# Transposing the attention probabilities and V by DMA instead of on TensorE, in a layer of FFN, attention and FFN

## Chip, cores and metric

The kernel runs on all 8 cores of one Trainium2 chip. Each core computes one of the 8 batch elements, with no traffic between cores. The metric is the device time of one execution in microseconds, taken from the slowest core.

## What is computed

One layer of the "macaron" kind on x of shape (8, 2048, 1024): half a mixture-of-experts FFN, then causal attention with 16 heads whose queries and keys are each as wide as the model (1024) and whose values are 64 wide, then the other half FFN.

```python
x = x + 0.5 * ffn(layernorm(x), controller, f1, bias, f2)
x = x + attn(layernorm(x), Wkqv, bkqv, Wp, bp)
x = x + 0.5 * ffn(layernorm(x), controller, f1, bias, f2)

def attn(x, Wkqv, bkqv, Wp, bp):          # D = 1024, N = 2048, 16 heads
    y = einsum('bnd,hde->bhne', x, Wkqv) + bkqv
    k, q, v = y[..., :D], y[..., D:2*D], y[..., 2*D:]      # v: 64 columns
    A = einsum('bhnd,bhmd->bhnm', q, k) / sqrt(D)
    A = softmax(where(lower_triangle, A, -inf))
    sa = einsum('bhnm,bhmd->bnhd', A, v).reshape(b, N, D)
    return sa @ Wp + bp
```

The change lies in `attn` alone, between the softmax and the product with v.

## The kernel before

The program has four stages, one after the other on each core: the first FFN, the attention heads, the output projection (`wp`), the second FFN. Each stage waits for the one before. Instructions are put on the five engine queues by a small scheduler, `sch.emit(engine, function, waits, inc)`. Each engine executes its queue in the order written. There are five semaphores: sT counts finished TensorE groups, sV VectorE, sS ScalarE, sIO DMAs of the SP queue and sW DMAs of the GpSimd queue (16 for each DMA). A wait on sIO or sW is always made against everything issued on that queue so far.

The attention stage is a Python loop over 16 heads, written out in full. For a head h:

- Projection (L629 to L690). Five weight slices `wsl` come in by GpSimd DMA (L623), each as soon as the slice of the head before has been used. TensorE forms K, Q (8 tiles of 128 features x 2048 tokens each) and V (64 features x 2048 tokens) from the normalised input (L646). VectorE evicts K (L658) into `Kb`, ScalarE evicts Q (L669) into `Qb`, VectorE evicts V (L681) into `Vfm`, partitions 0 to 63.
- V by tokens (L695 to L709). V must have tokens on partitions for the product with P. Sixteen 128x128 TensorE transposes against `ident`, in four groups (L697), go to the PSUM tile `psT`, and four VectorE copies (L702) take the 64 wanted columns of each into `Vtm`. `psT_group` alternates between two halves of `psT`.
- Sixteen blocks of 128 queries (loop over qb, L711). Block qb has qb + 1 key tiles of 128 (the causal mask leaves the rest out). Its steps are: scores on TensorE (L726, 8 x 1 to 4 matmuls of up to 512 columns); the mask added on the diagonal tile by VectorE (L738); the row maximum (L744, L748); Exp on ScalarE into `Pst` with row sums (L757); sum and reciprocal (L768, L773); P scaled by VectorE (L778); P transposed tile by tile on TensorE (L788) and copied to `PTs` by VectorE in groups of four (L793); the product of `Vtm` and `PTs` (L809, qb + 1 matmuls of 128 columns); its eviction by ScalarE into `sa` (L817).

`Pst`, `PTs` and the PSUM banks alternate between even and odd blocks, so two blocks could be in flight. But TensorE's queue holds for each block scores, transposes, product, and then the scores of the next block. Exp of block qb waits for the transposes of block qb - 2 (`tr_done`), which have read the same `Pst`; the transposes wait for the product of block qb - 2 (`av_done`), which has read the same `PTs`. SP's queue carries no DMA in this stage.

Of the kernel before, what the change touches and what calls it, by code (L numbers as in the profile page):

```python
# [8 lines left out]
BF16 = mybir.dt.bfloat16  # L9
# [90 lines left out]
def build_program(stop_after=None, p1_tiles=NT, cut="full", p2_heads=H):  # L100
    nc = bass.Bass("TRN2", target_bir_lowering=False,
                   detect_race_conditions=RACE_CHECK[0])
# [21 lines left out]
    sch = Sched()  # L124
    stk = contextlib.ExitStack()
    with stk:
# [3 lines left out]
        ident = stk.enter_context(nc.sbuf_tensor("ident", [128, 128], BF16))  # L130
# [8 lines left out]
        psT = stk.enter_context(nc.psum_tensor("psT", [128, 2048], BF16))  # L139
# [451 lines left out]
        with p2:  # L591
            Qb = p2.enter_context(nc.sbuf_tensor("Qb", [128, 16384], BF16))
            Kb = p2.enter_context(nc.sbuf_tensor("Kb", [128, 16384], BF16))
            Vfm = p2.enter_context(nc.sbuf_tensor("Vfm", [128, 2048], BF16))
            Vtm = p2.enter_context(nc.sbuf_tensor("Vtm", [128, 1024], BF16))
            Pst = [p2.enter_context(nc.sbuf_tensor(f"Pst{i}", [128, 2048], BF16))
                   for i in range(2)]
            PTs2 = [p2.enter_context(nc.sbuf_tensor(f"PTs{i}", [128, 2048], BF16))
# [7 lines left out]
            SET = {0: [0, 1, 2, 3], 1: [3, 4, 5, 0]}  # L606
            bankS = {b: m1["sS"] for b in range(6)}
            bankV = {b: m1["sV"] for b in range(6)}
            g_consumed = {}
            exp_piece = {}  # L610
            o_evac = {}
            av_done = {}
# [2 lines left out]
            for h in range(p2_heads):  # L615
# [13 lines left out]
                for g in range(5):  # L629
                    g0, gw = GROUPS[g]  # L630
                    for jj in range(max(1, gw // 128)):
                        j = (g0 // 128) + jj
                        ofw = min(128, gw - 128 * jj)
                        for ts in range(4):
# [21 lines left out]
                            if j <= 7:  # L656
                                sch.emit("vector",
                                         lambda e, j=j, ts=ts, h=h: e.tensor_scalar_add(  # L658
                                             Kb[:, 2048 * j + 512 * ts:
                                                2048 * j + 512 * (ts + 1)],  # L660
                                             bank(ts),
                                             bkqv_sb[:, 17 * h + j: 17 * h + j + 1]),
                                         waits=[("sT", mmj), ("sV", v_init)],
                                         inc="sV")
                                ev[(j, ts)] = ("sV", sch.cnt["sV"])
                                bankV[ts] = sch.cnt["sV"]
                            elif j <= 15:
                                sch.emit("scalar",
                                         lambda e, j=j, ts=ts, h=h: e.activation(  # L669
                                             Qb[:, 2048 * (j - 8) + 512 * ts:  # L670
                                                2048 * (j - 8) + 512 * (ts + 1)],
                                             bank(ts), AF.Identity,
                                             bias=bkqvq_sb[:, 17 * h + j: 17 * h + j + 1],
                                             scale=1.0 / 32.0),
                                         waits=[("sT", mmj), ("sV", v_init)],
                                         inc="sS")
                                ev[(j, ts)] = ("sS", sch.cnt["sS"])
                                bankS[ts] = sch.cnt["sS"]
                            else:
                                sch.emit("vector",  # L680
                                         lambda e, ts=ts, h=h: e.tensor_scalar_add(  # L681
                                             Vfm[0:64, 512 * ts: 512 * (ts + 1)],
                                             psF[0:64, 512 * ts: 512 * ts + 512],
                                             bkqv_sb[0:64, 17 * h + 16: 17 * h + 17]),
                                         waits=[("sT", mmj), ("sV", v_init)],
                                         inc="sV")
                                ev[(j, ts)] = ("sV", sch.cnt["sV"])
                                bankV[ts] = sch.cnt["sV"]
# [3 lines left out]
                kq_v = max([v for (s_, v) in ev.values() if s_ == "sV"], default=0)  # L692
                vfm_done = max(ev[(16, ts)][1] for ts in range(4))

                for vg in range(4):  # L695
                    tiles = [
                        (lambda e, col, i2=4 * vg + q: e.transpose(  # L697
                            psT[:, col: col + 128],
                            Vfm[:, 128 * i2: 128 * (i2 + 1)], ident[:]))
                        for q in range(4)]  # L700
                    psT_group(tiles,
                              lambda e, col, vg=vg: e.tensor_copy(  # L702
                                  Vtm[:, 256 * vg: 256 * (vg + 1)].rearrange(
                                      "p (s v) -> p s v", s=4),
                                  psT[:, col: col + 512].rearrange(
                                      "p (s v) -> p s v", s=4)[:, :, 0:64]),
                              waits_extra=[("sV", vfm_done),
                                           ("sT", av_done.get((h - 1, 15), 0))])
                vtm_done = sch.cnt["sV"]  # L709

                for qb in range(16):  # L711
                    par = qb % 2
# [41 lines left out]
                    for i in order:  # L754
# [5 lines left out]
                                     bias=stat[:, 26 + par: 27 + par],  # L760
                                     accum_out=smx[:, 4 * par + i: 4 * par + i + 1]),
                                 waits=[("sV", mxd),
                                        ("sT", tr_done.get((h, qb - 2), 0))],
                                 inc="sS")
                        exp_piece[(h, qb, i)] = sch.cnt["sS"]
                        bankS[st[i]] = sch.cnt["sS"]
# [15 lines left out]
                    nrm = sch.cnt["sV"]  # L782
                    ntile = qb + 1
                    PTs = PTs2[par]
                    for tg in range((ntile + 3) // 4):
                        cnt4 = min(4, ntile - 4 * tg)
                        tiles = [
                            (lambda e, col, i2=4 * tg + q, par=par: e.transpose(  # L788
                                psT[:, col: col + 128],
                                Pst[par][:, 128 * i2: 128 * (i2 + 1)], ident[:]))  # L790
                            for q in range(cnt4)]
                        psT_group(tiles,
                                  lambda e, col, tg=tg, cnt4=cnt4, PTs=PTs: e.tensor_copy(  # L793
                                      PTs[:, 512 * tg: 512 * tg + 128 * cnt4],
                                      psT[:, col: col + 128 * cnt4]),
                                  waits_extra=[("sV", nrm),
                                               ("sT", av_done.get(
                                                   (h, qb - 2),
                                                   av_done.get((h - 1, 15), 0)))])
                    tr_done[(h, qb)] = sch.cnt["sT"]  # L800
                    ptv = sch.cnt["sV"]
                    ob = st[1]
                    for i2 in range(ntile):
                        w = []
                        if i2 == 0:
                            w = [("sV", max(ptv, vtm_done)),
                                 ("sS", bankS[ob]), ("sV", bankV[ob])]
                        sch.emit("tensor",
                                 lambda e, i2=i2, ob=ob, ntile=ntile, PTs=PTs: e.matmul(  # L809
                                     psF[0:64, 512 * ob: 512 * ob + 128],  # L810
                                     Vtm[:, 64 * i2: 64 * (i2 + 1)],
                                     PTs[:, 128 * i2: 128 * (i2 + 1)],
                                     start=(i2 == 0), stop=(i2 == ntile - 1)),
                                 waits=w, inc="sT" if i2 == ntile - 1 else None)
# [173 lines left out]
```

How the kernel before makes its waits and increments, by code:

```python
            def runner(engobj, items=items):  # L71
                for wl, fn, post in items:
                    for s, v in wl:
                        engobj.wait_ge(s, v)
                    if fn is not None:
                        inst = fn(engobj)
                        if post is not None:
                            inst.then_inc(post[0], post[1])
```

## Time and profile before

| | |
|---|---|
| two timed runs | 8627.35 and 9016.79 us, median 8822.07 us |
| profiled execution | 8544.42 us, span 8542.9 us on core 7 |
| spans of the 8 cores in it | 8511.2 to 8542.9 us, mean granted TensorE clock 0.778 to 0.781 |
| TensorE, VectorE, ScalarE busy | 62%, 22%, 15% of the span |
| attention stage | roughly 1700 to 7300 us in full slices; one head takes about 355 us |

The profile is one execution, seen on its slowest core. "Idle before" in a row is the time in which the engine had nothing to do before that instruction, with what released it. The granted clock is given as a share of 2.4 GHz. A DMA's time to landing runs from its issue to the moment its data has arrived. The chain is followed back from the last instruction to what released each step.

### The profile page before, as it was taken

To read this page: it belongs to the slowest core of one execution; us is meant where nothing else is said; L and a number is where in the kernel's file an instruction comes from. 1 tells how busy PE (TensorE), PEld (TensorE's weight loads), DVE (VectorE), ACT (ScalarE), POOL (GpSimd) and SP (SyncE) were. 2 spreads that over 40 slices of the span, in tenths; PEclk is the share of its full clock that TensorE was granted. 3 is DMA by queue.
4 is the path that set the end of the run, shared out by engine and by line. 5 is a ranking of instruction groups with operands and counts; after the bars stand their busy time and mean duration, and the time that the engine had idled before them with its cause. 6 is when DMAs were issued, how large, how long until landed. Compare 5 with 4: busy or idle time off the path is not lost.

```text
span 8542.9 us, 68729 instructions; the slowest of 8 cores (8511.2 to 8542.9 us)
## 1 busy us (share of the span) xinstructions
PE 5336.1 (62%) x24192; PEld 2467.5 (29%) x24192; DVE 1917.6 (22%) x4042; ACT 1239.2 (15%) x2572; POOL 175.5 (2%) x231
## 2 busy tenths in 40 slices
PE   4465466575775767757577576675756754545555
PEld 1122122233332333323333233332333322222222
DVE  2113111222222222222222222222222221210220
ACT  1112111111111111111111111111111111110110
POOL 0000000000000000000000000000000000000000
PEclk9687687787786878878788787886878877777777
DMA  3211213010100101101011010100101003322122
GB/s 73 53 27 37 54 26 51 6 21 1 21 15 6 21 1 21 15 6 21 1 20 15 6 21 4 17 15 6 21 3 18 1 1 107 59 47 36 38 45 42
DMA packets 170432, 213.87 MB, mean 25 GB/s; under 512 B 20816, under 2 KB 154224, under 8 KB 167792
## 3 DMA queue, kind: packets, MB, share of 16 engines
q0 software_dynamic: 154192, 155.24, 12.5%
q1 hardware_dynamic: 15904, 54.25, 1.7%
q8 instruction: 200, 3.28, 0.2%
q14 instruction: 136, 1.11, 0.0%
HBM read 339.49 MB, written 25.17 MB: 43 GB/s over the span
## 4 chain that ended last, share of the span: by engine, by line
PE 60%; DVE 15%; DMA 11%; issue 7%; ACT 6%; DVEq 1%; ACTq 0%; POOLq 0%; SPq 0%
PE psF L646 22%; PE psF L726 16%; PE psF L415 8%; ACT Pst L757 5%; PE psF L379 5%; DVE stat L744 5%; DMA f2b<-f 4%; DMA f2a<-f 3%; PE psF L809 3%; DVE PTs L793 2%; PE psT L788 2%; DVE Pst L778 2%; DVEq L74 1%; PE psF L336 1%; DMA f1b<-f 1%
## 5 line engine op out<-in xcount | busy, mean ns | idle before, releaser
L646 PE MATMUL psF<-ln_fm,wsl 128*128 128x512 bf16 x8704 | 1905.0, 382 | 42.3 <-DMA wsl<-wkqv 42.3
L726 PE MATMUL psF<-Kb,Qb 128*128 128x512 bf16 (+3 forms) x5120 | 1363.4, 439 | 0.0
L788 PE MATMUL psT<-ident,Pst 128*128 128x128 bf16 x2176 | 296.3, 300 | 1601.0 <-DVE Pst L778 1557.0
L646 PEld LDWEIGHTS psF<-ln_fm,wsl 128*128 128x128 bf16 x8704 | 860.9, 99 | 1081.6 <-issue 80.0
L726 PEld LDWEIGHTS psF<-Kb,Qb 128*128 128x128 bf16 x5120 | 569.7, 119 | 718.9 <-issue 461.4
L757 ACT ACTIVATE Pst<-psF,stat 128x512 bf16<-128x512 f32 (+3 forms) x640 | 399.0, 623 | 2117.5 <-DVE stat L748 2080.6
L788 PEld LDWEIGHTS psT<-ident,Pst 128*128 128x128 bf16 x2176 | 198.2, 130 | 1752.4 <-issue 1752.4
L415 PE MATMUL psF<-mhb,f2b 128*128 128x512 bf16 x1024 | 343.3, 511 | 336.0 <-DMA f2b<-f 328.0
L669 ACT ACTIVATE Qb<-psF,bkqvq_sb 128x512 bf16<-128x512 f32 x512 | 351.9, 687 | 1386.6 <-PE psF L646 1386.5
L415 PE MATMUL psF<-mha,f2a 128*128 128x512 bf16 x1024 | 342.3, 510 | 329.3 <-DMA f2a<-f 321.4
L658 DVE TENSOR_SCALAR Kb<-psF,bkqv_sb 128x512 bf16<-128x512 f32 x512 | 384.5, 751 | 611.7 <-PE psF L646 611.7
L738 DVE TENSOR_TENSOR psF<-psF,mneg 128x128 f32<-128x128 f32 x256 | 76.7, 300 | 1688.2 <-PE psF L726 1685.7
L809 PE MATMUL psF<-PTs,Vtm 128*64 128x128 bf16 x2176 | 277.8, 310 | 219.5 <-DVE PTs L793 219.5
L744 DVE TENSOR_REDUCE stat<-psF 128x1 f32<-128x512 f32 (+3 forms) x640 | 391.5, 612 | 71.7 <-DVE psF L738 7.4
L793 DVE COPY PTs<-psT 128x512 bf16<-128x512 bf16 (+3 forms) x640 | 246.3, 385 | 313.8 <-PE psT L788 277.1
L809 PEld LDWEIGHTS psF<-PTs,Vtm 128*64 128x64 bf16 x2176 | 224.7, 168 | 274.9 <-issue 274.9
L415 PEld LDWEIGHTS psF<-mhb,f2b 128*128 128x128 bf16 x1024 | 122.9, 124 | 556.3 <-issue 513.6
L415 PEld LDWEIGHTS psF<-mha,f2a 128*128 128x128 bf16 x1024 | 122.5, 124 | 549.1 <-issue 506.4
L681 DVE TENSOR_SCALAR Vfm<-psF,bkqv_sb 64x512 bf16<-64x512 f32 x64 | 47.5, 743 | 948.8 <-PE psF L646 948.8
L379 PE MATMUL psF<-lfb,f1b 128*128 128x512 bf16 x1024 | 250.8, 389 | 13.2 <-DMA f2b<-f 13.2
L817 ACT ACTIVATE sa<-psF 64x128 bf16<-64x128 f32 x256 | 69.2, 270 | 1248.2 <-PE psF L809 1248.2
L379 PE MATMUL psF<-lfa,f1a 128*128 128x512 bf16 x1024 | 247.3, 385 | 0.0
(106 smaller groups left out, 2237.7 us busy)
## 6 DMA issues: line engine op xcount, KB each, us to landing
wsl<-wkqv POOLq DMA_DIRECT2D x64, 1024.0 KB, 8.6
f2a<-f POOLq DMA_DIRECT2D x64, 512.0 KB, 5.4
f2b<-f POOLq DMA_DIRECT2D x64, 512.0 KB, 5.4
f1a<-f POOLq DMA_DIRECT2D x8, 1024.0 KB, 11.3
xta<-x SPq DMA_DIRECT2D x4, 2048.0 KB, 8.5
xs<-xta SPq DMA_DIRECT2D x4, 2048.0 KB, 7.6
x1t<-xs SPq DMA_DIRECT2D x4, 2048.0 KB, 8.1
xs<-x1t SPq DMA_DIRECT2D x4, 2048.0 KB, 6.6
```

The source lines that it names most:

```text
L379: sch.emit("tensor", lambda e, j=j, c=c, hb=hb: e.matmul(bank(hb), f1_sb[:, 4096 * c + 128 * j: 4096 * c + 128 * (j + 1)], lnfm[:, 512 * c ...
L415: sch.emit("tensor", lambda e, k=k, dbl=dbl, gu=gu: e.matmul(bank(dbl), f2sl[gu % 3][:, 512 * (k % 4) + 128 * dbl: 512 * (k % 4) + 128 * ( ...
L646: outap=outap, ts=ts: e.matmul(outap, wsl[g][:, gw * c + 128 * jj: gw * c + 128 * jj + ofw], ln2_fm[:, 2048 * c + 512 * ts: 2048 * c + 512 ...
L658: lambda e, j=j, ts=ts, h=h: e.tensor_scalar_add(Kb[:, 2048 * j + 512 * ts: 2048 * j + 512 * (ts + 1)], bank(ts), bkqv_sb[:, 17 * h + j: 1 ...
L669: lambda e, j=j, ts=ts, h=h: e.activation(Qb[:, 2048 * (j - 8) + 512 * ts: 2048 * (j - 8) + 512 * (ts + 1)], bank(ts), AF.Identity, bias=b ...
L726: lambda e, c=c, i=i, kw=kw, st=st, qb=qb: e.matmul(bank(st[i], kw), Qb[:, 2048 * c + 128 * qb: 2048 * c + 128 * (qb + 1)], Kb[:, 2048 * c ...
L744: sch.emit("vector", lambda e, i=i, kw=kw, st=st: e.reduce_max(stat[:, 20 + i: 21 + i], bank(st[i], kw), AX), waits=[("sV", sch.cnt["sV"]) ...
L757: lambda e, i=i, kw=kw, st=st, par=par: e.activation(Pst[par][:, 512 * i: 512 * i + kw], bank(st[i], kw), AF.Exp, bias=stat[:, 26 + par: 2 ...
L778: sch.emit("vector", lambda e, par=par, W=W: e.tensor_scalar_mul(Pst[par][:, 0:W], Pst[par][:, 0:W], smx[:, 12 + 2 * par: 13 + 2 * par]), ...
L788: (lambda e, col, i2=4 * tg + q, par=par: e.transpose(psT[:, col: col + 128], Pst[par][:, 128 * i2: 128 * (i2 + 1)], ident[:]))
L793: lambda e, col, tg=tg, cnt4=cnt4, PTs=PTs: e.tensor_copy(PTs[:, 512 * tg: 512 * tg + 128 * cnt4], psT[:, col: col + 128 * cnt4]),
L809: lambda e, i2=i2, ob=ob, ntile=ntile, PTs=PTs: e.matmul(psF[0:64, 512 * ob: 512 * ob + 128], Vtm[:, 64 * i2: 64 * (i2 + 1)], PTs[:, 128 * ...
```

## The change

The TensorE transposes of V and of P, and the VectorE copies behind them, go. In their place the SP queue issues one DMA transpose from SBUF to SBUF each: `Vfm` to `Vtm` once per head, `Pst` to `PTs` once per block. A DMA transpose takes its source 128 columns at a time and writes each such group transposed.

- `Vtm` doubles in width, since all 128 columns of a transposed tile are kept; the product reads the first 64 of each 128.
- The lower half of `Vfm` is set to zero once, ahead of the loop over heads.
- Each transpose waits for its input (sV), for the product that last read its destination (sT), and for all DMAs issued on SP before (sIO).
- The eviction of V waits for the DMA transpose of V of the head before. Exp of block qb waits on sIO in place of sT. The product with V waits for sIO of its block's transpose in place of sV.

```diff
-            Vtm = p2.enter_context(nc.sbuf_tensor("Vtm", [128, 1024], BF16))
+            Vtm = p2.enter_context(nc.sbuf_tensor("Vtm", [128, 2048], BF16))
...
+            sch.emit("vector", lambda e: e.memset(Vfm[64:128, :], 0.0),
+                     waits=list(entry2), inc="sV")
             g_consumed = {}
+            vt_io_prev = [0]
...
-                                         waits=[("sT", mmj), ("sV", v_init)],
+                                         waits=[("sT", mmj), ("sV", v_init),
+                                                ("sIO", vt_io_prev[0])],
...
-                for vg in range(4):
-                    tiles = [
-                        (lambda e, col, i2=4 * vg + q: e.transpose(
-                            psT[:, col: col + 128],
-                            Vfm[:, 128 * i2: 128 * (i2 + 1)], ident[:]))
-                        for q in range(4)]
-                    psT_group(tiles,
...
-                vtm_done = sch.cnt["sV"]
+                sch.emit("sync", lambda e: e.dma_start_transpose(
+                    Vtm[:].rearrange("p (i q) -> p i q", i=16),
+                    Vfm[:].rearrange("p (i k) -> p i k", i=16)),
+                    waits=[("sV", vfm_done), ("sT", av_done.get((h - 1, 15), 0)),
+                           ("sIO", sch.cnt["sIO"])],
+                    inc="sIO", inc_amt=16)
+                vt_io_prev[0] = sch.cnt["sIO"]
...
                                  waits=[("sV", mxd),
-                                        ("sT", tr_done.get((h, qb - 2), 0))],
+                                        ("sIO", tr_done.get((h, qb - 2), 0))],
...
-                    for tg in range((ntile + 3) // 4):
-                        cnt4 = min(4, ntile - 4 * tg)
-                        tiles = [
-                            (lambda e, col, i2=4 * tg + q, par=par: e.transpose(
...
-                    tr_done[(h, qb)] = sch.cnt["sT"]
-                    ptv = sch.cnt["sV"]
+                    sch.emit("sync", lambda e, par=par, ntile=ntile, PTs=PTs: e.dma_start_transpose(
+                        PTs[:, 0: 128 * ntile].rearrange("p (i q) -> p i q", i=ntile),
+                        Pst[par][:, 0: 128 * ntile].rearrange("p (i k) -> p i k", i=ntile)),
+                        waits=[("sV", nrm),
+                               ("sT", av_done.get((h, qb - 2),
+                                      av_done.get((h - 1, 15), 0))),
+                               ("sIO", sch.cnt["sIO"])],
+                        inc="sIO", inc_amt=16)
+                    pt_io = sch.cnt["sIO"]
+                    tr_done[(h, qb)] = pt_io
...
-                            w = [("sV", max(ptv, vtm_done)),
+                            w = [("sIO", pt_io),
                                  ("sS", bankS[ob]), ("sV", bankV[ob])]
...
-                                     Vtm[:, 64 * i2: 64 * (i2 + 1)],
+                                     Vtm[:, 128 * i2: 128 * i2 + 64],
```

## Rows read from the trace of the kernel before

**Rows 1.** The page: span, busy shares, the chain by engine and line, group L788.

```profile
span 8542.9 us, 68729 instructions; the slowest of 8 cores (8511.2 to 8542.9 us)
PE 5336.1 (62%) x24192; PEld 2467.5 (29%) x24192; DVE 1917.6 (22%) x4042; ACT 1239.2 (15%) x2572; POOL 175.5 (2%) x231
...
PE 60%; DVE 15%; DMA 11%; issue 7%; ACT 6%; DVEq 1%; ACTq 0%; POOLq 0%; SPq 0%
PE psF L646 22%; PE psF L726 16%; PE psF L415 8%; ACT Pst L757 5%; PE psF L379 5%; DVE stat L744 5%; DMA f2b<-f 4%; DMA f2a<-f 3%; PE psF L809 3%; DVE PTs L793 2%; PE psT L788 2%; DVE Pst L778 2%; DVEq L74 1%; PE psF L336 1%; DMA f1b<-f 1%
...
L788 PE MATMUL psT<-ident,Pst 128*128 128x128 bf16 x2176 | 296.3, 300 | 1601.0 <-DVE Pst L778 1557.0
```

**Rows 2.** Stretches: projection, then attention, of one head.

```profile
core 7: us, PE busy (x) PEld busy (x) DVE busy (x) ACT busy (x) POOL busy (x), PEclk, DMA share, GB/s
2818.00:2938.50 120.50, 119.52 (x548) 53.97 (x546) 26.99 (x36) 22.25 (x33) 3.49 (x4) 0.99 0.23 34
2938.50:3173.30 234.80, 120.69 (x609) 62.74 (x610) 61.52 (x164) 32.65 (x95) 0.88 (x1) 0.69 0.01 2
```

**Rows 3.** Timeline, the block with 8 key tiles.

```profile
3010.52 0.30 DVE L738 TENSOR_TENSOR psF<-psF,mneg 128x128 f32<-128x128 f32 x1 [7.25 <-PE psF L726]
...
3015.17 0.49 DVE L778 TENSOR_SCALAR Pst<-Pst,smx 128x1024 bf16<-128x1024 bf16 x1
...
3015.91 1.01 PE L788 MATMUL psT<-ident,Pst 128*128 128x128 bf16 x8 [5.57 <-DVE Pst L778]
3016.67 0.95 DVE L793 COPY PTs<-psT 128x512 bf16<-128x512 bf16 x2 [1.01 <-PE psT L788]
...
3017.87 1.03 PE L809 MATMUL psF<-PTs,Vtm 128*64 128x128 bf16 x8 [0.95 <-DVE PTs L793]
...
3018.84 6.00 PE L726 MATMUL psF<-Kb,Qb 128*128 128x512 bf16 x24
```

**Rows 4.** Timeline, scaling of P and product, one and sixteen tiles.

```profile
2943.36 0.26 DVE L778 TENSOR_SCALAR Pst<-Pst,smx 128x128 bf16<-128x128 bf16 x1
...
2944.52 0.28 PE L809 MATMUL psF<-PTs,Vtm 128*64 128x128 bf16 x1 [0.55 <-DVE PTs L793]
...
3167.15 0.75 DVE L778 TENSOR_SCALAR Pst<-Pst,smx 128x2048 bf16<-128x2048 bf16 x1
...
3171.46 1.88 PE L809 MATMUL psF<-PTs,Vtm 128*64 128x128 bf16 x16 [0.85 <-DVE PTs L793]
```

**Rows 5.** Waits of SP's queue: us in total, times, longest.

```profile
SPq L74 <- PE psF L809: 5750.7, 1, 5750.7
```

**Rows 6.** DMA issues of SP's queue: count, KB each, median us to landing.

```profile
cta<-ctrl SPq DMA_DIRECT2D x1, 512.0 KB, 7.2
...
bkqv_sb<-bkqv_c SPq DMA_DIRECT2D x1, 136.0 KB, 3.1
...
ident<-c_ident SPq DMA_DIRECT2D x1, 32.0 KB, 1.7
...
xs<-x1t SPq DMA_DIRECT2D x4, 2048.0 KB, 6.6
```

**Rows 7.** Timeline of SP, the first two DMAs.

```profile
1.07 0.39 SPq L146 DMA_DIRECT2D ident<-c_ident  x1
2.82 0.34 SPq L146 DMA_DIRECT2D mneg<-c_mneg  x1
```

**Rows 8.** The page, DMA queues: packets, MB, share of 16 engines.

```profile
q0 software_dynamic: 154192, 155.24, 12.5%
```

**Rows 9.** Timeline, last eviction of V and first scores of a head.

```profile
2937.70 0.74 DVE L681 TENSOR_SCALAR Vfm<-psF,bkqv_sb 64x512 bf16<-64x512 f32 x1 [0.99 <-PE psF L646]
...
2940.31 0.61 PE L726 MATMUL psF<-Kb,Qb 128*128 128x128 bf16 x8
```

**Rows 10.** Stretches, 11 tiles: transposes, product and scores, later scores (clock before DMA).

```profile
3066.60:3069.10 2.50, 1.49 (x11) 1.01 (x11) 1.21 (x3) 0.00 (x0) 0.00 (x0) 0.50 0.00 0
3069.20:3073.80 4.60, 4.58 (x19) 2.32 (x20) 0.00 (x0) 0.27 (x1) 0.00 (x0) 0.50 0.00 0
3073.95:3077.50 3.55, 3.55 (x17) 1.47 (x15) 0.00 (x0) 0.00 (x0) 0.00 (x0) 0.99 0.00 0
```

More of the change, by code:

```diff
@@ L693, in build_program @@
                 vfm_done = max(ev[(16, ts)][1] for ts in range(4))
-                for vg in range(4):
-                    tiles = [
-                        (lambda e, col, i2=4 * vg + q: e.transpose(
-                            psT[:, col: col + 128],
-                            Vfm[:, 128 * i2: 128 * (i2 + 1)], ident[:]))
-                        for q in range(4)]
-                    psT_group(tiles,
[L702 to L708, printed above, removed]
-                vtm_done = sch.cnt["sV"]
+                sch.emit("sync", lambda e: e.dma_start_transpose(
[5 more added lines that the diff above has]
+                vt_io_prev[0] = sch.cnt["sIO"]
                 for qb in range(16):
@@ L784, in build_program @@
                     PTs = PTs2[par]
-                    for tg in range((ntile + 3) // 4):
-                        cnt4 = min(4, ntile - 4 * tg)
-                        tiles = [
-                            (lambda e, col, i2=4 * tg + q, par=par: e.transpose(
[L789 to L799, printed above, removed]
-                    tr_done[(h, qb)] = sch.cnt["sT"]
-                    ptv = sch.cnt["sV"]
+                    sch.emit("sync", lambda e, par=par, ntile=ntile, PTs=PTs: e.dma_start_transpose(
[8 more added lines that the diff above has]
+                    tr_done[(h, qb)] = pt_io
                     ob = st[1]
```

## Prediction

> **What bounds the kernel now.** I read the page first: a span of 8542.9 us, a chain that is 60% TensorE and 15% VectorE, and the two largest matmul groups L646 (Q, K and V of a head) and L726 (scores) on it [rows 1]. No engine is full: TensorE is busy 62% of the span. So the question is not which engine has too much to do but who waits for whom. The table by stretches of one head says where: 120.5 us of projection in which TensorE is busy all the time, then 234.8 us of attention in which it is busy for 120.7 [rows 2]. There are 16 such heads, so half of the attention stretch, about 114 us a head, is waiting.
>
> The timeline of one block of 128 queries (the one with 8 key tiles) shows the waiting is a plain relay [rows 3]. The scores are done when the mask is added at 3010.52; maximum, Exp, sum, reciprocal and the scaling of P (L778) follow one another to 3015.17 + 0.49 = 3015.66; then eight TensorE transposes (L788), two copies out of PSUM (L793), and the product with V (L809) starts at 3017.87. The next block's scores are queued on TensorE behind that product, so nothing overlaps: every microsecond between the end of L778 and the start of L809, which I call the handoff, is a microsecond of the span. This happens 256 times, as the page's row for L788 counts (256 waits for L778) [rows 1].
>
> So I need the handoff now. It is 0.90 us with one tile (2943.62 to 2944.52), 2.21 with eight (3015.66 to 3017.87), 3.56 with sixteen (3167.90 to 3171.46) [rows 3, 4]. The sixteen blocks of this head, read in the same way, add to 38.6 us, a mean of 2.41; a straight line between the first and the last gives 35.7. Over 16 heads that is 618 us. It is all that the change to P can remove.
>
> **What the change adds, P.** One DMA transpose per block on SP's queue in place of both steps. Nothing is queued ahead of it: SP waited 5750.7 us at a stretch through the attention stage [rows 5]. The wait for older transposes is already met, since each product with V waits for its own. Exp's new wait (the transpose of the block before) is met too, because the scores of a block stand behind the product of the block before. What remains is one DMA round trip, in full view:
>
> - Waking. The first small DMA lands at 1.07 + 1.7 = 2.77, and SP issues the next at 2.82, 0.05 later [rows 6, 7]. TensorE starts 0.25 us after the end of L778 [rows 3]; I take 0.25 for SP behind VectorE too, and 0.1 for TensorE behind the landing. Together 0.35.
> - The transfer. No transpose by DMA is in this trace, so I bound it by plain transfers of SP's queue [rows 6]. The least is 1.7 us for 32 KB, which is exactly one 128x128 bf16 tile. For growth with size the rows spread widely. Below: 2 MB in 6.6 us, (6.6 - 1.7) / 63 = 0.078 us per further tile. Above: 136 KB in 3.1 us gives (3.1 - 1.7) / 3.25 = 0.43; 512 KB of 512-byte rows in 7.2 us gives 0.37. A transpose moves 256-byte pieces, on chip only. I take 0.25, midway between 0.078 and 0.43: not as good as a large plain copy, because the pieces are small, and not as bad as the small loads, because they also shared the engines with the weight loads.
> - Farthest above: queue 0 carried 154192 packets in 12.5% of 16 engines' time, 0.125 x 16 x 8543 / 154192 = 0.111 us each [rows 8]. Were the pieces handled like these packets, 128 pieces on 16 engines would be 8 x 0.111 = 0.89 us a tile.
>
> The handoff after is then 2.05 + 0.25 (n - 1) for n tiles: 2.05 at one, 5.8 at sixteen, per head 16 x 2.05 + 120 x 0.25 = 62.8 us. Against 38.6 that is +24.2 per head, **+387 us** in all. At 0.078 it is 42.2, +3.6 per head, +58 in all; at 0.43 it is 84.4, +733; at 0.89 it is 139.6, +1616. Even the cheapest row doesn't make it a gain, since the fixed part alone, 2.05, is most of the 2.41 it replaces.
>
> The Trainium skill, "VectorE: DVE Perf Modes", section The three transpose paths, lists a 128x128 bf16 transpose at 1309 ns by DMA and 390 ns by TensorE, and advises TensorE where PSUM will do. The trace agrees with the smaller figure only loosely: eight transposes take 1.01 us together, and with both copies the handoff is 0.28 us a tile [rows 3]. If 1309 ns were paid tile after tile, the estimate from that page would be 16 x 2.05 + 120 x 1.31 = 190 us a head, over 2400 us more in all.
>
> **The change, V.** Sixteen transposes (L697) and four copies (L702) stood on TensorE's queue between the last V eviction (end 2938.44) and the first scores (2940.31) [rows 9]. Without them the scores could start some 0.25 us after the eviction, 1.62 earlier. But the first block's P transpose waits for the V transpose, 16 tiles: 0.25 to wake plus 1.7 + 15 x 0.25 = 5.45, landed 5.70 us after the eviction, while P is ready 0.25 + (2943.62 - 2940.31) = 3.56 after it [rows 4, 9], and would be issued 0.25 later. So 1.9 us of new wait against 1.62 saved: +0.3 a head, +5 in all. With 0.078 the cover holds, -26 in all; with 0.43 it is about +48. Zeroing half of Vfm is one VectorE instruction, once.
>
> **Costed at nothing.** VectorE loses 640 copies, which stood on the relay and are in the handoff already. Vtm's wider stride and the padded columns change no matmul. The clock I leave too. The granted clock is 0.50 (1.2 GHz) during transposes and for the first part of each score group, 1.00 or nearly (2.4 GHz) at its end [rows 10]. In the block with 11 tiles it stays at 0.50 until 4.6 us after the start of the product with V, 7.2 us after that of the transposes, and is at 0.99 right behind; between transposes and product TensorE idles. So I read the rise as following the unbroken work from the product on, and taking the transposes away leaves that work as it was. If they did help, the rise would come later by at most the handoff, about 2.2 us at half speed, 1.1 us for some 13 blocks a head: 230 us more. That stays in the upper end.
>
> **Sum.** 387 + 5 = +392 us on the profiled execution's own 8544.4: 8936. Of the two runs shown the lower, 8627, lies 83 us above the profiled one, and the same change on it gives 9019. I put the time between, 8980. The median shown, 8822, is a mean of 8627 and 9017, so a run like the upper one would show about 9410.
>
> **Rivals.**
> - *Plain-copy speed.* Transposes run at 0.078 us a tile: 58 - 26 = +32 us, about 8577, no change that can be told. For it: on chip there is no HBM to wait for. Against it: small pieces, and a 0.25 us shift in the fixed part alone is 64 us. The Trainium skill, "Advanced Engine Details and Errata", section X-Bar Transpose (TRN2), says transposes are as fast as ordinary DMAs; no row here shows it. I give "within 2%" 0.20, which also holds the middle ground: 2% is 171 us, a mean handoff under 3.08.
> - *Packet-bound.* At 0.89 us a tile P costs +1616. V's transpose takes 15 us and holds up the first block by 11.5 less 1.6, +158: together near 10320. Against it: those packets are casting loads from HBM. Chance 0.08.
> - *Faster.* The fixed part is mostly the way to HBM, and SBUF to SBUF has none: if the round trip with both wakes came to less than 2.41 - 171 / 256 = 1.74 us on average over 1 to 16 tiles, the handoff would shrink. At 1.4 us flat it would be -259, about 8285. For it: a flat cost would beat the present way for large blocks (3.56 at sixteen). Against it: nothing on SP's queue landed in under 1.7. Chance 0.04.
> - *Forecast*, +170 to +800: 0.68.
>
> About 2% is what a measurement of this kernel can tell from no change. Slower by over 2% holds the forecast and the packet-bound case, 0.76; within 2%, 0.20; faster, 0.04. The range leaves out the packet-bound case and most of the faster one: from 8690 (the plain-copy sum with a slightly dearer fixed part, on a run a little above the profiled one) to 9450 (0.43 a tile with part of the clock's price, or the forecast on a run like the upper one shown).
>
> **What would show it.** Right: in the blocks of the profile after, TensorE's wait ahead of the product with V is put down to a DMA into PTs, the landing time grows from about 2 us at one tile to 5 or 6 at sixteen, and the attention stretch of a head grows from 235 us to about 259. The projection stretch stays at 120. The wait for V's transpose shows only in each head's first block. Wrong: landings that don't grow with size, a clock that rises at another point behind the start of the product, or a projection stretch that changes. The forecast falls with the slope: each 0.1 us a tile is 192 us of the span, each 0.1 of the fixed part 26.

## Result, and the profile after

The change makes the kernel slower: the ratio to the kernel before is 1.037, 95% interval 1.032 to 1.043. The median of 11 runs is 9058.6 us (8849.8 to 9400.0), that of 10 runs of the kernel before 8692.6 us (8541.3 to 9016.8). Both medians take in executions in which the cores of one half of the chip or of both were granted a lower TensorE clock; the ratio and everything below compare executions, or single cores, without that. The profiled one took 8849.75 us against 8544.42, and its span is 305 us longer.

The page of the kernel after, to be held against [rows 1]:

```profile
span 8848.0 us, 62348 instructions; the slowest of 8 cores (8816.4 to 8848.0 us)
PE 5004.8 (57%) x21760; PEld 2250.4 (25%) x21760; DVE 1655.0 (19%) x3339; ACT 1238.3 (14%) x2572; POOL 175.5 (2%) x231
...
PE 55%; DMA 20%; DVE 12%; ACT 6%; issue 6%; DVEq 1%; ACTq 0%; SPq 0%; POOLq 0%
PE psF L649 22%; PE psF L722 15%; DMA PTs<-Pst 9%; PE psF L415 8%; ACT Pst L753 5%; PE psF L379 5%; DVE stat L740 4%; DMA f2b<-f 3%; DMA f2a<-f 3%; PE psF L798 3%; DVE Pst L774 1%; PE psF L336 1%; DMA Vtm<-Vfm 1%; DMA f1b<-f 1%; DVE psF L734 1%
...
L798 PE MATMUL psF<-PTs,Vtm 128*64 128x128 bf16 x2176 | 277.8, 310 | 2453.4 <-DMA PTs<-Pst 2453.4
```

TensorE works 331 us less and VectorE 263 us less, and the kernel takes longer. In the chain DMA stands where that work stood: 9% of the span is now the DMA from `Pst` to `PTs`, where transposes and copies had 4%. In the last row TensorE's waits ahead of the product with V, 2453.4 us in all, are all put down to that DMA. They begin at the end of the scores and so contain the softmax too; the part behind the softmax, the handoff, is read below.

The stretches of one head, projection and then attention, against [rows 2]:

```profile
core 3: us, PE busy (x) PEld busy (x) DVE busy (x) ACT busy (x) POOL busy (x), PEclk, DMA share, GB/s
2899.60:3020.20 120.60, 120.26 (x560) 55.31 (x560) 26.25 (x35) 22.25 (x33) 3.49 (x4) 0.98 0.23 30
3020.20:3276.00 255.80, 99.86 (x458) 49.20 (x458) 45.70 (x121) 32.60 (x95) 0.88 (x1) 0.67 0.13 23
```

The projection is unchanged, 120.6 us for 120.5. Attention takes 255.8 us for 234.8. Of the 21.0 between them 0.9 comes from where the windows begin, after the change ahead of V's last eviction, before it behind that eviction. Counted from the end of that eviction to the end of the last product, this head takes 254.9 us for 234.9. Sixteen times 20.0 is 320; this head is a dear one, with the second longest wait in its first block, and the mean over the 16 heads is 18.4.

The timeline of that head after the change: first block, block with 8 tiles, block with 16, against [rows 3, 4, 9]. Columns are the start, the duration, the engine and its instruction; an SP row's duration is the time SP is busy issuing.

```profile
3020.40 0.74 DVE L684 TENSOR_SCALAR Vfm<-psF,bkqv_sb 64x512 bf16<-64x512 f32 x1 [0.98 <-PE psF L649]
3021.29 0.61 PE L722 MATMUL psF<-Kb,Qb 128*128 128x128 bf16 x8 [1.07 <-DVE Vfm L684]
3021.32 3.82 SPq L699 DMA_TRANSPOSE Vtm<-Vfm  x1
...
3024.34 0.26 DVE L774 TENSOR_SCALAR Pst<-Pst,smx 128x128 bf16<-128x128 bf16 x1
...
3027.30 1.11 SPq L781 DMA_TRANSPOSE PTs<-Pst  x1
3029.81 0.28 PE L798 MATMUL psF<-PTs,Vtm 128*64 128x128 bf16 x1 [7.92 <-DMA PTs<-Pst]
...
3108.16 0.49 DVE L774 TENSOR_SCALAR Pst<-Pst,smx 128x1024 bf16<-128x1024 bf16 x1
3108.82 1.22 SPq L781 DMA_TRANSPOSE PTs<-Pst  x1
3112.14 1.03 PE L798 MATMUL psF<-PTs,Vtm 128*64 128x128 bf16 x8 [8.86 <-DMA PTs<-Pst]
...
3268.68 0.75 DVE L774 TENSOR_SCALAR Pst<-Pst,smx 128x2048 bf16<-128x2048 bf16 x1
3269.61 1.87 SPq L781 DMA_TRANSPOSE PTs<-Pst  x1
3274.17 1.14 PE L798 MATMUL psF<-PTs,Vtm 128*64 128x128 bf16 x9 [13.71 <-DMA PTs<-Pst]
```

With eight tiles the handoff is now 3108.65 to 3112.14, 3.49 us for 2.21; with sixteen 3269.43 to 3274.17, 4.74 for 3.56. In the first block P is ready at 3024.60, but SP issues its transpose only at 3027.30, when V's has landed.

The DMA issues of the kernel after: count, median us from issue to landing.

```profile
PTs<-Pst SPq DMA_TRANSPOSE x256, 3.1
...
Vtm<-Vfm SPq DMA_TRANSPOSE x16, 4.6
```

Reading all 256 blocks of both traces, and of two experiments below (all tiles in every block, on core 1; plain copy), in this way gives, in us, each a mean over 16 heads:

```
tiles in the block                     1     2     4     8    12    16   sum of 256
handoff, before                     0.92  1.48  1.70  2.22  3.03  3.55        622
handoff, after                      4.08  2.58  2.87  3.52  4.12  4.77        945
  of it end of L774 to SP's issue   1.66  0.14  0.20  0.21  0.18  0.20         71
  of it issue to landing            2.28  2.31  2.43  3.07  3.69  4.32        814
  of it landing to the product      0.14  0.14  0.24  0.25  0.25  0.25         61
issue to landing, all 16 tiles      4.34  4.32  4.33  4.33  4.33  4.37       1109
issue to landing, plain copy        1.79  1.83  1.99  2.31  2.61  2.93        600
```

The handoffs grew by 323 us. The first scores of a head start 0.15 us after V's eviction for 1.86 before, 27 us saved. Together +296 of the 305. The attention stage as a whole, from the first matmul of the projection to the end of the last product, grew from 5690 to 5987 us, +297; it runs from 1391 to 7082 us in the kernel before, not from roughly 1700 to 7300 as the table of times has it. The remaining 8 us lie outside it: the stage starts 14 us later, and what follows is 6 shorter.

### The profile page after: what moved, and what is told of

It reads as the page before. It is cut to its first block, busy times and chain, and to the rows that moved or that the text cites. A ratio compares the mean times of both kernels' runs of the same rounds, so it can differ in the third digit from the quotient of the medians.

```text
span 8848.0 us, 62348 instructions; the slowest of 8 cores (8816.4 to 8848.0 us)
## 1 busy us (share of the span) xinstructions
PE 5004.8 (57%) x21760; PEld 2250.4 (25%) x21760; DVE 1655.0 (19%) x3339; ACT 1238.3 (14%) x2572; POOL 175.5 (2%) x231
## 3 DMA queue, kind: packets, MB, share of 16 engines
q8 instruction: 179, 2.93, 0.1%
## 4 chain that ended last, share of the span: by engine, by line
PE 55%; DMA 20%; DVE 12%; ACT 6%; issue 6%; DVEq 1%; ACTq 0%; SPq 0%; POOLq 0%
PE psF L649 22%; PE psF L722 15%; DMA PTs<-Pst 9%; PE psF L415 8%; ACT Pst L753 5%; PE psF L379 5%; DVE stat L740 4%; DMA f2b<-f 3%; DMA f2a<-f 3%; PE psF L798 3%; DVE Pst L774 1%; PE psF L336 1%; DMA Vtm<-Vfm 1%; DMA f1b<-f 1%; DVE psF L734 1%
## 5 line engine op out<-in xcount | busy, mean ns | idle before, releaser
L798 PE MATMUL psF<-PTs,Vtm 128*64 128x128 bf16 x2176 | 277.8, 310 | 2453.4 <-DMA PTs<-Pst 2453.4
L626 POOL DMA_DIRECT2D wsl<-wkqv x80 | 69.9, 874 | 5381.3 <-PE psF L649 5021.1
L443 DVE TENSOR_TENSOR xtb<-xtb,psT 128x512 f32<-128x512 f32 x32 | 22.0, 688 | 693.9 <-PE psT L437 690.1
L443 DVE TENSOR_TENSOR xta<-xta,psT 128x512 f32<-128x512 f32 x32 | 22.0, 688 | 690.9 <-PE psT L437 687.8
```

The lines of the kernel that those rows point to most:

```text
L798: lambda e, i2=i2, ob=ob, ntile=ntile, PTs=PTs: e.matmul(psF[0:64, 512 * ob: 512 * ob + 128], Vtm[:, 128 * i2: 128 * i2 + 64], PTs[:, 128 ...
```

## Experiments

**One part at a time.** The first kernel moves only P to the DMA, with V's transposes and copies back on TensorE and VectorE:

```diff
-                sch.emit("sync", lambda e: e.dma_start_transpose(Vtm..., Vfm...), ...)
+                for vg in range(4): ...   # V's transposes and copies as before
...
-                            w = [("sIO", pt_io),
+                            w = [("sIO", pt_io), ("sV", vtm_done),
```

> P by DMA, V back on TensorE with its four copies. Theory (the round trip of P's transpose is the whole loss): V's part is a draw, since its 16 scores start 1.72 us earlier in the changed kernel (28 us) and its first blocks wait 1.46 us longer (23 us); so about 8853 us against 8848 in span, ratio to the kernel before 1.036. Rival (the V transpose, which takes 4.3 to 6.0 us, carries part of the loss): 50 us or more below the changed kernel.

Ratio 1.037 (1.027 to 1.047), span 8852.0 us. The first block's handoff falls from 4.08 to 2.68 us, 22 us over 16 heads, and the scores start 27 us later again. The attention stage, as a mean of the 8 cores, is 6004 us, against 5690 before the change and 5988 after it. The loss is P's.

The second moves only V:

```diff
-                    sch.emit("sync", lambda e, ...: e.dma_start_transpose(PTs..., Pst...), ...)
+                    for tg in range((ntile + 3) // 4): ...   # P's transposes and copies as before
...
-                            w = [("sIO", pt_io),
+                            w = [("sV", ptv), ("sIO", vt_io_prev[0]),
```

> V by DMA, P back on TensorE. Theory: the first product of a head is ready about 4.4 us after V's eviction in this order, about when V's transpose lands, so the 1.72 us that the scores start earlier stay saved: 28 us less, span about 8515, ratio 0.997, not to be told from 1 in time but visible as a start of the scores 0.15 us after the eviction. Rival (DMA latency costs here too): ratio 1.005 or more.

Ratio 0.997 (0.992 to 1.002), span 8515.1 us. The time came out as expected, the account only half: the scores did start 0.15 us after the eviction, 27 us saved, but the first product waits for V after all, its handoff 1.98 us for 0.92, which gives 17 back. The attention stage is 5663 us as a mean of the 8 cores, 26 less than before the change, so there is a gain that these two terms, 10 us together, don't explain in full. The ratio alone can't tell it from no change.

**All tiles in every block.** Does the landing time stand on the path one to one? Here every DMA takes all 16 tiles of `Pst`, which is set to zero once at the start:

```diff
-                        PTs[:, 0: 128 * ntile].rearrange("p (i q) -> p i q", i=ntile),
-                        Pst[par][:, 0: 128 * ntile].rearrange("p (i k) -> p i k", i=ntile)),
+                        PTs[:].rearrange("p (i q) -> p i q", i=16),
+                        Pst[par][:].rearrange("p (i k) -> p i k", i=16)),
```

> Every block of the changed kernel transposes all 16 tiles of Pst; the product still reads only its own. Theory (landing time stands on the path one to one and grows with size): landings of 4.32 us in every block in place of 2.28 to 4.33, 69.1 us a head against 50.9, so 18.2 x 16 = 292 us more, span about 9140. Rival (the round trip is a fixed latency, or partly hidden): under 100 us more.

Every landing takes 4.3 us:

```profile
PTs<-Pst SPq DMA_TRANSPOSE x256, 4.3
Vtm<-Vfm SPq DMA_TRANSPOSE x16, 4.4
```

On core 1 the handoffs sum to 1241 us for 945, +296 against 292 expected, with the product reading no more than before. The fastest run took 9204 us, 354 more than the kernel after; that is its cores 0 to 3, at a mean clock of 0.745 to 0.746. Its cores 4 to 7, at 0.756 to 0.758, took 9109 to 9142 us, on average 9130, where the 8 cores of the kernel after average 8834: again +296, and what was expected (9140). Trace and span both show the landing time on the path one to one.

**Transposes as idle work.** I had put no cost on the clock. Here TensorE makes P's transposes as before while the DMA is under way, and nobody reads them:

```diff
+                    for i2 in range(ntile):
+                        sch.emit("tensor", lambda e, i2=i2, par=par: e.transpose(
+                                     psT[:, 128 * i2: 128 * i2 + 128],
+                                     Pst[par][:, 128 * i2: 128 * (i2 + 1)], ident[:]),
+                                 waits=[("sV", nrm)] if i2 == 0 else [], ...)
                     ob = st[1]
```

> The changed kernel with the TensorE transposes of P put back as idle work: they run into PSUM while the DMA is under way, nobody reads them. They end well before the DMA lands, so they cost nothing on the path. Theory (the clock rises by the unbroken work from the product on): score stretches sum to 1396 us as without them, span 8848 within 30. Rival (transposes bring the clock up sooner, and the changed kernel lost that): score stretches up to 230 us shorter, span down to 8620.

Span 8845.1 us. Groups by line, busy us and mean ns of one behind the count; the last row is the score group of the kernel after:

```profile
L722 PE MATMUL psF<-Kb,Qb 128*128 128x512 bf16 (+3 forms) x5120 | 1353.8, 436 | 17.1 <-DVE Vfm L684 17.1
...
L806 PE MATMUL psF<-PTs,Vtm 128*64 128x128 bf16 x2176 | 277.7, 310 | 634.7 <-DMA PTs<-Pst 634.7
L794 PE MATMUL psT<-ident,Pst 128*128 128x128 bf16 x2176 | 271.8, 306 | 1544.7 <-DVE Pst L775 1544.7
...
L722 PE MATMUL psF<-Kb,Qb 128*128 128x512 bf16 (+3 forms) x5120 | 1348.9, 435 | 17.2 <-DVE Vfm L684 17.2
```

A score matmul takes 436 ns on average with 2176 transposes ahead of it, 435 without them, and 439 in the kernel before. The stretches from a block's first score matmul to its mask sum to 1400 us with, 1396 without. On the whole the transposes did nothing for the clock of the scores. The group also shows what a busy time is worth: 272 us of TensorE work were added at no cost.

**A plain copy.** What does the transposing add to a DMA?

```diff
-                    sch.emit("sync", lambda e, ...: e.dma_start_transpose(
-                        PTs[...].rearrange(...), Pst[par][...].rearrange(...)),
+                    sch.emit("sync", lambda e, ...: e.dma_start(
+                        PTs[:, 0: 128 * ntile], Pst[par][:, 0: 128 * ntile]),
```

> P's DMA is an ordinary SBUF-to-SBUF copy of the same bytes on the same queue with the same waits, so P reaches the product untransposed and the output is not the reference's. It measures what the transpose adds to a DMA. Theory (a tile costs more transposed than copied): landings of 1.7 us at one tile and about 2.9 at sixteen, as 0.078 us a tile from the 2 MB stores says; mean 2.3 against the measured 3.2, so about 230 us less than the changed kernel, span 8620. Rival (transposes run at the speed of ordinary DMAs): same landings as the changed kernel, span 8848.

P reaches the product untransposed, so this kernel computes something else and only its times count. Ratio 1.011 (1.007 to 1.015), span 8638.2 us. The DMA issues by size:

```profile
PTs<-Pst SPq DMA_DIRECT2D x16, 512.0 KB, 2.9
...
PTs<-Pst SPq DMA_DIRECT2D x16, 256.0 KB, 2.3
...
PTs<-Pst SPq DMA_DIRECT2D x16, 32.0 KB, 1.7
```

From 32 to 512 KB the landing grows by (2.93 - 1.79) / 15 = 0.076 us a tile, what the 2 MB stores of [rows 6] gave. A transpose costs 0.5 us more at one tile and 1.4 more at sixteen. Even the plain copy, 730 us of handoffs for 622, would not have beaten TensorE: it is ahead at sixteen tiles (3.38 us for 3.55) and loses by its fixed part in the small blocks.

**Taking the handoff out of the open.** If the relay is the cause, the order of the queues is worth more than either way to transpose. In the next two kernels the scores of block q + 1 stand on TensorE ahead of block q's transposes and product, VectorE evicts the product between the maximum and the sum of the next block, and the score matmuls run chunk by chunk (a chunk is up to 512 key columns, one PSUM bank):

```diff
-                for qb in range(16):   # scores, softmax, transposes, product, eviction
+                scores(0); soft_a(0); soft_b(0)          # soft_a: mask to Exp, soft_b: sum to scaling
+                for qb in range(16):
+                    if qb < 15: scores(qb + 1)
+                    xpose(qb); product(qb)               # DMA kernel: soft_a(qb + 1) ahead of these
+                    if qb < 15: soft_a(qb + 1)
+                    evac(qb)                             # VectorE copy in place of ScalarE
+                    if qb < 15: soft_b(qb + 1)
...
-                    for c in range(8):
-                        for i in range(nb):
+                    for i in ([1, 2, 0, 3] if nb == 4 else list(range(nb))):
+                        for c in range(8):
```

> The kernel before with the order of the blocks changed: the scores of block q+1 stand on TensorE ahead of transposes and product of block q, in chunks that leave the shared banks for last, and VectorE evicts the product. Theory (the attention stretch is long because nothing overlaps): a pair of blocks takes scores + softmax + handoff + product once, about 5.4 + 5.7 + 2.4 + 1.1 = 14.6 us, so 7.3 a block in place of 14.7, over 1500 us less in all; span about 6800, ratio 0.80. Rival (VectorE or the clock becomes the bound): less than 800 us gained.

> The changed kernel with the same order, its transposes by DMA. Theory (a handoff costs its full time only while it is in the open; overlapped, two blocks share it): the 323 us that the DMA handoff is longer shrink to half or less, so this kernel ends 0 to 170 us behind the reordered TensorE kernel, near 6900. Rival (the DMA's time stays on the path whatever the order): 300 us or more behind it. Third: freed from transposes and copies, TensorE and VectorE gain more than the latency costs, and this kernel ends ahead.

> The reordered TensorE kernel once more, for a comparison with the reordered DMA kernels at the same clock. Expected: span 7105 as its undisturbed cores had, 0.83 of the kernel before, 90 to 100 us behind the reordered DMA kernel (7013), nearly all of it in blocks 13 to 16, where its transposes stand behind scores that wait for banks.

The DMA kernel: ratio 0.822 (0.819 to 0.825), span 7013.1 us. The TensorE kernel, second time: ratio 0.832 (0.829 to 0.836), span 7113.8 (the first time its cores 4 to 7 had 7095.5 to 7106.6). So the theory of the relay holds, 1430 us gained on one side and 1835 on the other, if less than the "over 1500" on TensorE's. Order, chunks and the engine of the eviction changed together, and none was tried alone. And the third outcome came true, which I had not favoured: the DMA kernel is 100 us ahead. From one scaling of P to the next, means over 16 heads, the two are close up to 12 tiles. The last four distances sum to 51.3 us with DMA and 61.0 with TensorE, 155 us over 16 heads; in the shorter blocks TensorE leads by 60. The timeline of the block with 12 tiles, first the DMA kernel:

```profile
2117.11 7.79 PE L724 MATMUL psF<-Kb,Qb 128*128 128x512 bf16 x32 [0.60 <-DVE sa L841]
...
2117.91 0.62 DVE L788 TENSOR_SCALAR Pst<-Pst,smx 128x1536 bf16<-128x1536 bf16 x1
2118.70 1.43 SPq L801 DMA_TRANSPOSE PTs<-Pst  x1
2124.84 0.86 PE L826 MATMUL psF<-PTs,Vtm 128*64 128x128 bf16 x12
```

and the TensorE kernel (second time):

```profile
2124.66 8.23 PE L728 MATMUL psF<-Kb,Qb 128*128 128x512 bf16 x32 [2.56 <-DVE sa L852]
...
2127.55 0.62 DVE L792 TENSOR_SCALAR Pst<-Pst,smx 128x1536 bf16<-128x1536 bf16 x1
2132.74 0.61 PE L808 MATMUL psT<-ident,Pst 128*128 128x128 bf16 x8
2133.30 0.95 DVE L813 COPY PTs<-psT 128x512 bf16<-128x512 bf16 x2 [5.12 <-PE psT L808]
...
2135.10 0.83 PE L837 MATMUL psF<-PTs,Vtm 128*64 128x128 bf16 x12 [0.85 <-DVE PTs L813]
```

The same 12 tiles: the DMA transposes beside the next block's scores, and the product starts the moment they are done, with no wait. TensorE's transposes must stand behind those scores (2132.74, 4.57 us after P is ready) and the product starts another 2.36 us later, behind the copies. In such a block the handoff is covered, and what counts is whose time it takes, no longer how long it is. It is not covered everywhere: in the whole DMA kernel TensorE still waits 527.6 us for the DMA into `PTs`, softmax included, and in the short blocks its length still tells.

**Two more banks.** With P and V by DMA the attention stage has no use for `psT`. Its two PSUM banks were given to the odd blocks, so that no two neighbouring blocks share a bank:

```diff
-            SET = {0: [0, 1, 2, 3], 1: [3, 4, 5, 0]}
+            SET = {0: [0, 1, 2, 3], 1: [4, 5, 6, 7]}     # 6 and 7: psX, in psT's place
```

> The reordered DMA kernel, with the two PSUM banks of psT, which the attention stage no longer needs, given to the odd blocks' scores: two full sets of four banks, so no block waits for the Exp of the block before. Theory (the last four blocks of a head are slow because their scores wait for shared banks): their mean distance falls from 12.8 us (13.1, 12.2, 12.4, 13.6) to about 10, 11 us less per head, 170 in all, span about 6840. Rival (the softmax chain on VectorE and ScalarE, 8.0 to 8.8 us there, with the handoff behind it, already sets the distance): under 50 us.

Ratio 0.820 (0.816 to 0.823), span 7006.4: my theory missed, the last four distances sum to 51.2 us for 51.3. TensorE's waits for VectorE in this kernel, us in total, times and longest:

```profile
PE psF L730 <- DVE sa L847: 141.3, 90, 3.4
```

TensorE waits for the eviction of the product, since the scores of block q + 2 write the bank in which the product of block q stood. That eviction waits on VectorE's queue behind the next maximum, and of the score chunks I had put the one with that bank first. The last experiment moves it to the end:

```diff
-                    for i in ([1, 2, 0, 3] if nb == 4 else list(range(nb))):
+                    for i in {1: [0], 2: [0, 1], 3: [0, 2, 1], 4: [0, 2, 3, 1]}[nb]:
```

> The eight-bank kernel with one more thing changed: of a block's score chunks the one that writes the bank of the product two blocks before comes last (0, 2, 3, 1). In the eight-bank kernel's trace TensorE stops ahead of that chunk until VectorE has evicted the product, and that eviction stands on VectorE's queue behind mask and maximum of the next block; at twelve to sixteen tiles it is the first chunk, so all 32 matmuls wait. Theory (that wait, not the shared banks, sets the last blocks' distance): 3.6 us at one such place, 141 us of waits for the eviction in all; their mean distance falls from 12.8 to about 10.5, span 6850 to 6900. Rival (the softmax chain with the handoff sets it): no change, 7000.

Ratio 0.809 (0.805 to 0.813), span 6904.8 us, 102 less than with the chunk first; the last four distances sum to 44.7 us. This is the fastest kernel of the study. I expected 6850 to 6900 and a mean distance of 10.5 us; it is just outside, with 11.2. TensorE's order of chunks was not tried in the TensorE kernel, where the eviction costs too (2.56 us ahead of the scores in the row above): how much of the DMA kernel's lead would be left with both orders at their best stays open.

## Why the prediction was right, point by point

**The relay.** The handoff is in the open in every block. Read block by block, the growth of the handoffs less V's gain gives 296 us of the 305, the experiment with all tiles added 296 us of handoff by lengthening nothing but the landings, and the reordered kernels gained over 1400 us by covering it together with the softmax. Of the signs named, TensorE's wait for the DMA into `PTs` came true, the projection stayed, the attention stretch grew to 254.9 us for "about 259", and the landing grew to 4.3 us at sixteen tiles for "5 or 6". Two slips carry no weight: the count of 256 stands in the view of the waits, not in the row of L788, and Exp's new wait is for the transpose two blocks before, not one.

**What is removed.** 618 us was the estimate from one head, 622 is the sum.

**The handoff after.** This is where the size was off: +387 us forecast for P, +300 measured (945 less 23 us of waiting for V, less 622). Of forecast handoffs of 1005 us 922 were left. The terms: the wakes came to 0.20 and 0.25 us, 0.45 for my 0.35. One tile lands in 2.28 us for my 1.7. The growth is nothing up to three tiles and then (4.32 - 2.43) / 12 = 0.158 us a tile, where I had 0.25. The fixed part was too low by 0.7, wakes included, worth about 167 us over all blocks, and the slope too high, worth about 250. That the first took back two thirds of the second is luck. The wrong step was the choice midway between 0.078 and 0.43, where 0.158 lies under a quarter of the way. The upper end, and the 0.37 of the 512 KB row, came from loads out of HBM beside the weight loads; no run separates which of the two made them dear.

**V.** Forecast as a draw (+5 us), and by its waits it is one: 27 us saved, 23 lost. The saving is 1.71 us a head where 1.62 was foreseen, the wait 1.46 us on average for 1.9. V's landing varies with the head, from 4.3 to 6.0 us, while a block of P with as many tiles always takes 4.3; in the first block the loads of `wsl` are under way. But the attention stage says that V's part gained a little: with V by DMA it is 26 us shorter where P is left to TensorE (5663 for 5690) and 16 shorter where P goes by DMA (5988 for 6004). So some 12 to 16 us of gain stand in no term of the sum.

**The clock.** Put at nothing, and in the sum it was: the idle transposes moved the mean of the score matmuls by 1 ns. The reading behind it fails, though, and by a sign that the prediction itself names as wrong. It had the clock rise with the unbroken work from the product on, so at the same place in both kernels. Stretches of the same head, from the product with V to the rise of the clock and behind it, first before the change (core 7; ten and twelve tiles), then after it (core 3):

```profile
3051.20:3056.90 5.70, 5.70 (x22) 2.78 (x23) 0.00 (x0) 0.27 (x1) 0.00 (x0) 0.50 0.00 0
3057.00:3059.50 2.50, 2.50 (x13) 1.07 (x11) 0.00 (x0) 0.00 (x0) 0.00 (x0) 1.00 0.00 0
3087.70:3091.00 3.30, 3.29 (x18) 2.02 (x19) 0.00 (x0) 0.27 (x1) 0.00 (x0) 0.50 0.02 5
3091.10:3095.80 4.70, 4.70 (x27) 2.19 (x25) 0.00 (x0) 0.00 (x0) 0.00 (x0) 1.00 0.00 0
...
3145.50:3149.00 3.50, 3.50 (x17) 1.89 (x18) 0.00 (x0) 0.27 (x1) 0.00 (x0) 0.50 0.02 5
3149.10:3152.70 3.60, 3.60 (x19) 1.58 (x17) 0.00 (x0) 0.00 (x0) 0.00 (x0) 1.00 0.00 0
3184.20:3190.00 5.80, 5.80 (x25) 2.98 (x26) 0.00 (x0) 0.27 (x1) 0.00 (x0) 0.50 0.00 0
3190.10:3193.50 3.40, 3.40 (x20) 1.57 (x18) 0.00 (x0) 0.00 (x0) 0.00 (x0) 1.00 0.00 0
```

TensorE works without a break in all of them. With ten tiles the granted clock goes from 0.50 (1.2 GHz) to 1.00 (2.4 GHz) 5.7 us behind the start of the product before the change and 3.6 after it; with twelve, 3.3 before and 5.8 after. So the change did move the rise, by 2 us and more in single blocks. Over all blocks the moves nearly cancel (1363 us of score matmuls before, 1349 after). No run shows why, so the cost of nothing was right by luck as much as by reading.

**The rivals.** Plain-copy speed was refuted as a description of the transpose, by the kernel that copies, though 0.078 us a tile was the right price of a copy. Packet-bound at 0.89 us a tile is refuted by the 0.158, but more by its price than by its form. The queues' packets while the transpose of eight tiles runs (3108 to 3112 us), then queue 1 on the page of the kernel after and on that of the plain copy:

```profile
q1 hardware_dynamic: 1056, 0.26, 34.9%
...
q1 hardware_dynamic: 335904, 133.97, 6.5%
...
q1 hardware_dynamic: 86048, 133.96, 4.4%
```

A tile is 132 packets, and each takes 0.349 x 16 x 4 / 1056 = 0.021 us of an engine where the prediction took 0.111. At 16 engines that is an estimate of 0.17 us a tile, near the slope of 0.158; the copy, with half the slope, moves the same bytes with 249856 packets fewer, of the 287232 that P's 2176 tiles make at 132 each. That the number of packets sets the slope is argued from this, not tested.

The faster case needed a mean handoff of 1.74 us; it was 3.69.

**The range.** 8690 to 9450 holds both the profiled 8850 and the median of 9059. The sum, 8936, is 86 us above the profiled execution, which is the comparison that tests its terms. The stated 8980 lies 79 below the median, but the median of the kernel before had moved too, from the 8822 that was shown to 8693, so that nearness is luck.

## What to carry to other kernels

Before swapping one way of moving data for another, look whether the time from its input to its user stands in the open, and if it does, compare latencies, not engine busy time: 594 us of engine work were removed here and the span grew by 305. If it can be covered, first cover it by the order of the queues (17 to 18% here), and then try the way that takes no time on the engine that covers it (another 100 us here, with neither order at its best). A wait for a shared buffer should stand as late in its queue as it can: one chunk's place was worth 102 us.

## What the runs showed of the hardware

- A DMA transpose from SBUF to SBUF issued on SP takes 2.3 us to land for one to three 128x128 bf16 tiles and 0.158 us for each further one, 4.3 us for sixteen, within 0.05 us over the 16 heads at most sizes, within 0.2 at one and at three tiles. A plain copy of the same bytes takes 1.8 us and 0.076 us a tile.
- SP is busy for longer with a transpose than with a copy: 1.1 us at one tile and 2.0 at sixteen, where each plain copy took 0.46 to 0.47 whatever its size.
- The Trainium skill, "VectorE: DVE Perf Modes", section The three transpose paths, gives 1309 ns for a 128x128 transpose by DMA. No run here shows such a figure, neither as the time of one (2.28 us) nor of a further tile (0.158 us). The Trainium skill, "Advanced Engine Details and Errata", section X-Bar Transpose (TRN2), has transposes as fast as ordinary DMAs; here they are slower, and a further tile takes twice as long as copied (0.158 us for 0.076).
- Transposes on TensorE between softmax and product left the mean time of the following score matmuls as it was: 436 ns with them, 435 without.
- The place at which TensorE's clock rises from 0.50 to 1.00 behind the start of a product moved from 5.7 to 3.6 us (ten tiles) and from 3.3 to 5.8 us (twelve) when the transposes went to the DMA; TensorE worked without a break from the product to the rise in all four.
